# Two chained attention layers on eight cores: row tiles of one unit over two banks, fp32 products in one piece, and a new order of stages

## The chip, the cores and the metric

The kernel runs on the 8 cores of one Trainium2 chip, as one program in which each core works on its own half of one image. The metric is the device time in microseconds (us) of the slowest core. Lower is better.

## The reference

Input `x` is 4 x 256 x 64 x 64; n is the 4096 positions of an image.

```python
# layer 0
q = einsum('dc,bcn->bdn', q_weight, xf); k = einsum('dc,bcn->bdn', k_weight, xf)
v = einsum('oc,bcn->bon', v_weight, xf)
attn = softmax(einsum('bdi,bdj->bij', q, k), axis=-1)
x = gamma0 * einsum('bcj,bij->bci', v, attn) + x
# layer 1
f, g, h = (einsum('bcn,oc->bon', xf, w) + b for w, b in ((wf, bf), (wg, bg), (wh, bh)))
attn = softmax(einsum('bcq,bck->bqk', f, g), axis=-1)
x0 = einsum('bck,bqk->bcq', h, attn)
out = (einsum('bcn,oc->bon', x0, wv) + bv) * gamma1 + x
```

D is 32 channels for q, k, f, g and h. Both softmaxes are taken over 4096 keys, with the row's maximum subtracted.

## The kernel before, in words

**Units.** A core owns 2048 of an image's 4096 positions, four blocks of 512 queries: units 0 to 3. For layer 1 it also needs g and h of the other 2048 positions. It computes these itself from layer 0's attention (units 4 to 7, "other units", with products of 128 columns `u` in place of the 256 of x). Layer 1's own four blocks are units 8 to 11; 12 stands for unit 8's maximum taken again once its last keys are there.

**Prologue** (PE's loop over the 8 blocks of positions in the order ARRIVAL, L792 to L806). `project_qk` (L529) makes q and k of block i + 2 in fp32, ACT and DVE split them into a high and a low part and stack them (`stack_hi`, `stack_lo`), POOL copies. `project_u` (L542) makes 16 small products of `u`; `row_tile` (L565) makes four tiles of unit 0's scores. With `U_LATE = 2` the u products stand ahead of the row tiles in blocks 0 to 5 and behind them in the last two.

**Row tiles.** A row tile is 128 queries by 512 keys. PE writes it to a PSUM bank, DVE takes the negated maximum of each row (`rowmax`, L1031), and in layer 0 ACT writes the exponentials back in place and sums them (`rowsum`, L863: one activation and a read of the accumulator). Then the bank is free. The first 32 tiles (unit 0) use four banks, all later ones alternate between the two banks of `mx` (`row_bank`, `row_before`). `maximum`, `weights` and `factor` turn the eight partial maxima and sums of each row into the softmax's maximum and factor.

**Steps of layer 0** (256 of them, t; a step is one unit and 128 keys; from t = 20 on own and other units alternate). On PE: `scores` of step t + 5, the row tiles planned here (for own units half of them ahead and half between the two channel halves of the sums), the stages planned here, then `sums` (six matmuls for an own unit, two for another). On ACT: the exponentials of t + 5, a share of the roundings `hi` of t + 4, row sums, stages. On DVE: row maxima, `split` of t + 4, stages. On POOL: `p_lo` (L507), and until t = 18 the splits of x (L442, L444). The letters of SPLITS say for each step which engines make the high and the low part.

**Stages** stand at planned steps (`plan`, L119; the list `js` in L173 and L178): after a unit's last step come `take_sums` (DVE), `values0` and `values1` (PE, fp32 products with w_v), `residual` (DVE), `project1` (PE: f, g and h; `fold1` for other units), then g_hi, f_hi, h_keep (ACT), g_lo, f_lo (DVE), `turn_h` (PE) and `h_take` (ACT). `product` (L558) runs an fp32 product's last matmul in two pieces, 448 and `TAIL` = 64 columns.

**Layer 1** has 64 steps w of 256 keys, 16 per block. ACT's exponential of a step covers 1024 elements in two banks (L934). POOL adds the two halves (L516, ring of six), DVE adds two such sums where a group has one in `DOUBLED` (L1118), and PE sums a whole group of steps at its end (`sums1`, L703) in rounds: three products with h (L723) and one with ones (L729) side by side. `groups_of` (L85) cuts a block into groups. Row tiles of units 9 to 11 are spread over steps by WROWS; they need maxima alone.

Of the kernel before, what the change touches and what calls it, by code (L numbers as in the profile page):

```python
# [31 lines left out]
P = 128  # L32
# [24 lines left out]
U_LATE = 2  # L57
TAIL = 64
# [7 lines left out]
WROWS = ((0, 9), (9, 25), (26, 41))  # L66
# [6 lines left out]
Q_STACKS = ((22, 25, 28), (70, 73, 76), (134, 137, 140))  # L73
# [158 lines left out]
ROWS0 = NBLK * SUB * NBLK  # L232
assert all((unit < LAYER1) == (k < ROWS0) for k, (unit, s, c) in enumerate(ROWS))


def last_row(unit):
# [3 lines left out]
    if unit == AGAIN:  # L240
# [7 lines left out]
SPLITS = ("caaccccccccccccccccccadaccccccccccccccacaccaccabccbbbdccbcacccac"  # L248
          "ccdbacaccccaacccaaccbccaacbbacccacaccccccccccbaaccacacccacaccccc"
          "ccccacaaaccccaacccccccacacccacccacccccccacccacacccacbccdccacccad"  # L250
          "cccaawaaaaaaaadacaadbccaaacdbabbaadacacabdcaaaabadcdcaadacaaaaaa")
# [8 lines left out]
def build(nc, x, xt, w_all, w_fgh, w_v, w_vn, w_o, gamma, b_fgh, b_o, out):  # L260
    with ExitStack() as ctx:
# [69 lines left out]
        mx, acc, aux = psum("mx", 2), psum("acc"), psum("aux")  # L331
        wide = [st, acc_own]
        first_banks = [mx[:, 0, :], mx[:, 1, :], acc[:, 0, :], aux[:, 0, :]]

        def row_bank(k):
            return first_banks[k % 4] if k < FIRST_ROWS else mx[:, k % 2, :]

        def row_before(k):

            if k < FIRST_ROWS:  # L340
                return k - 4
            return FIRST_ROWS - 4 + k % 2 if k < FIRST_ROWS + 2 else k - 2
# [177 lines left out]
        def _(eng):  # L520
# [37 lines left out]
            def product(to, weights, moving, start, stop):  # L558

                if not stop:  # L560
                    return eng.matmul(to, weights, moving, start=start, stop=False, skip_group_check=True)
                eng.matmul(to[:, :-TAIL], weights, moving[:, :-TAIL], start=start, stop=True, skip_group_check=True)  # L562
                return eng.matmul(to[:, -TAIL:], weights, moving[:, -TAIL:], start=start, stop=True, skip_group_check=True)

            def row_tile(k):  # L565
                unit, s, c = ROWS[k]
                if k >= 4:
                    before = row_before(k)
                    if before < ROWS0:
                        eng.wait_ge(rowsum_ok, before + 1)  # L570
                    else:
                        eng.wait_ge(rowmax_ok, before + 1)
# [39 lines left out]
            def sums(t, rows):  # L612
# [35 lines left out]
            def values(unit, c):  # L648
# [3 lines left out]
                for k in range(CT):  # L652
                    mm = product(values_bank(unit, c), w_v_sb[:, k, c * P:(c + 1) * P], y[:, k, :],
                                 start=(k == 0), stop=(k == CT - 1))
                mm.then_inc(v_psum, 1)

            def project1(unit):
                take_aux(h_rows_ok, stacked(unit), fg_ok, fg_steps(stacked(unit)))
                eng.wait_ge(x1_ok, CT * (unit + 1))
                for k in range(CT):  # L660
                    mm = product(aux[0:3 * D, 0, :], w_fgh_sb[:, k, :], x_own[:, k, at(unit)],
                                 start=(k == 0), stop=(k == CT - 1))
                mm.then_inc(fgh_psum, 1)

            def fold1(unit):
                take_aux(h_rows_ok, stacked(unit), fg_ok, fg_steps(stacked(unit)))
                eng.wait_ge(gsum_ok, 2 * (unit - NOWN + 1) - (unit == NBLK - 1))
                if unit == NBLK - 1:
                    eng.matmul(aux[0:3 * D, 0, :], fold[0:2 * D, :], gh0[:, at(unit - NOWN)], start=True, stop=False,
                               skip_group_check=True)  # L670
                product(aux[0:3 * D, 0, :], fold[:, :], y[:, 0, :], start=(unit < NBLK - 1), stop=True)\
                    .then_inc(fgh_psum, 1)
# [89 lines left out]
            def widen(unit, c, to=None):  # L762
# [4 lines left out]
                product(to, w_o_sb[:, c * P:(c + 1) * P], x0n[:, :], start=True, stop=True).then_inc(o_psum, 1)  # L767
# [24 lines left out]
            for i in range(NBLK):  # L792
# [7 lines left out]
                for s in range(SUB if i < NBLK - U_LATE else 0):  # L800
                    project_u(i, s)
# [3 lines left out]
                for s in range(SUB if i >= NBLK - U_LATE else 0):  # L805
# [39 lines left out]
        def _(eng):  # L845
# [24 lines left out]
            def weights(unit):  # L870
                kind, idx = kind_of(unit)
                eng.wait_ge(nm_step[kind], 4 * idx + 1)
                for s in range(SUB):
                    ins = eng.activation(wgt[:, kind, s, :], negmax[:, kind, s, :], ACT.Exp, scale=-1.0,
# [123 lines left out]
        def _(eng):  # L998
# [32 lines left out]
            def rowmax(k):  # L1031
                unit, s, c = ROWS[k]
                eng.wait_ge(rows_psum, k + 1)
                eng.tensor_reduce(negmax[:, maxima_of(unit), s, c:c + 1], row_bank(k), AX.X, ALU.max, negate=True)\  # L1034
                   .then_inc(rowmax_ok, 1)

            def maximum(unit):
# [4 lines left out]
                over = NBLK - 1 if unit == LAYER1 else NBLK  # L1042
# [12 lines left out]
            def factor(unit):  # L1055
                kind, idx = kind_of(unit)
                eng.wait_ge(wgt_ok[kind], idx + 1)
                eng.tensor_tensor(wl[:, kind, :, :], wgt[:, kind, :, :], lpart[:, kind, :, :], ALU.mult)\
                   .then_inc(l_step[kind], 1)
                eng.wait_ge(l_step[kind], 3 * idx + 1)  # L1060
                eng.tensor_reduce(lsum[:, kind, :], wl[:, kind, :, :], AX.X, ALU.add).then_inc(l_step[kind], 1)
# [199 lines left out]
```

## Time and profile before

| what | us |
|---|---|
| median of 3 runs (629.8 to 633.32) | 631.95 |
| the profiled execution | 628.66 |
| its span on core 4, the slowest (the cores: 623.7 to 626.9) | 626.9 |
| PE busy, of the span | 593.5 (95%) |
| ACT busy | 474.9 (76%) |
| DVE busy | 452.5 (72%) |
| POOL busy | 423.1 (67%) |

The profiled execution's time holds its span and what lies around it. Durations below are of that execution. A busy PE counts matmuls that overlap in its pipeline, so its share is read together with the distance from one matmul to the next. The chain that ended last runs through PE for 69% of the span, through DVE for 11% and ACT for 9%.

### The profile page before, as it was taken

How to read it: one execution, taken by the hardware profiler on the slowest of the kernel's cores; microseconds unless marked ns; L12 is line 12 of the kernel's file. 1: busy time of each engine (PE TensorE's matmuls, PEld its weight loads, DVE VectorE, ACT ScalarE, POOL GpSimd, SP SyncE). 2: the span in 40 equal slices, each digit the busy share in tenths (PEclk: the TensorE clock that was granted, in tenths of full speed). 3: DMA queues.
4: the chain of work that ended last, by engine and by line, in shares of the span. 5: the costliest groups of instructions: out<-in, count | busy, mean ns of one | idle time of the engine just before them, and what ended most of it. 6: DMA issues, size and time to landing. Idle time of an engine off the chain costs nothing.

```text
span 626.9 us, 8026 instructions; the slowest of 8 cores (623.7 to 626.9 us)
## 1 busy us (share of the span) xinstructions
PE 593.5 (95%) x2616; PEld 398.2 (64%) x2616; DVE 452.5 (72%) x763; ACT 474.9 (76%) x1036; POOL 423.1 (67%) x349
## 2 busy tenths in 40 slices
PE   8998889999999999999999999999989999999896
PEld 4775567677757768776777776777756444444342
DVE  1887887977787778767778878368668687877543
ACT  3887889999799999879989977968658545444661
POOL 3179877984468867767987856666639646446693
PEclk9997999999999999999999999899999889999999
DMA  8910000000000000000000000000000000000001
GB/s 247 308 44 1 0 2 0 1 1 1 0 2 0 1 2 1 1 1 0 1 2 0 1 1 1 0 2 1 2 0 2 0 0 1 18 17 1 35 18 51
DMA packets 5034, 11.96 MB, mean 19 GB/s; under 512 B 800, under 2 KB 1152, under 8 KB 4480
## 3 DMA queue, kind: packets, MB, share of 16 engines
q1 hardware_dynamic: 4992, 11.44, 5.6%
q8 instruction: 21, 0.34, 0.2%
q14 instruction: 21, 0.17, 0.1%
HBM read 9.34 MB, written 2.10 MB: 18 GB/s over the span
## 4 chain that ended last, share of the span: by engine, by line
PE 69%; DVE 11%; ACT 9%; POOL 5%; issue 4%; DMA 1%; POOLq 0%; SPq 0%; ACTq 0%
PE mx L581 12%; PE acc_own L629 7%; PE st L609 7%; PE acc_own L630 7%; PE acc_own L631 7%; DVE negmax L1034 6%; PE acc L723 5%; PE acc L644 4%; ACT mx L867 4%; PE acc L645 3%; POOL s L516 2%; PE aux L562 2%; ACT e_t L901 2%; PE st L699 2%; PE acc_own L552 2%
## 5 line engine op out<-in xcount | busy, mean ns | idle before, releaser
L507 POOL TENSOR_TENSOR p_lo<-e_t,p_hi 128x512 fp32r<-128x512 f32 x225 | 288.3, 1301 | 115.3 <-DVE p_hi L1067 79.7
L1034 DVE TENSOR_REDUCE negmax<-mx 128x1 f32<-128x512 f32 x368 | 248.5, 687 | 119.7 <-PE mx L581 118.2
L867 ACT ACTIVATE mx<-mx,negmax 128x512 f32<-128x512 f32 x240 | 160.5, 669 | 41.2 <-DVE negmax L1034 39.2
L901 ACT ACTIVATE e_t<-st 128x512 f32<-128x512 f32 x256 | 154.1, 603 | 24.1 <-PE st L609 23.0
L581 PE MATMUL mx<-k_stack,q_stack 96*128 96x512 f32 x368 | 150.5, 424 | 10.8 <-ACT mx L867 8.8
L516 POOL TENSOR_TENSOR s<-e 128x512 f32<-128x512 f32 x64 | 82.8, 1322 | 47.9 <-PE acc L729 47.0
L1067 DVE TENSOR_REDUCE p_hi<-e_t 128x512 fp32r<-128x512 f32 x159 | 107.5, 677 | 4.5 <-ACT e_t L901 4.5
L609 PE MATMUL st<-q_stack,k_stack 98*128 98x512 f32 x256 | 104.7, 410 | 4.6 <-ACT e_t L901 3.6
L581 PEld LDWEIGHTS mx<-k_stack,q_stack 96*128 96x128 f32 x368 | 68.9, 192 | 63.1 <-ACT mx L867 27.9
L629 PE MATMUL acc_own<-p_hi,xt_hi 128*128 128x512 f32 x256 | 104.8, 410 | 1.1 <-DVE y L1090 1.0
L630 PE MATMUL acc_own<-p_hi,xt_lo 128*128 128x512 f32 x256 | 101.7, 397 | 0.0
L631 PE MATMUL acc_own<-p_lo,xt_hi 128*128 128x512 f32 x256 | 101.6, 397 | 0.0
L609 PEld LDWEIGHTS st<-q_stack,k_stack 98*128 98x128 f32 x256 | 48.5, 190 | 22.4 <-ACT e_t L901 9.4
L906 ACT ACTIVATE p_hi<-e_t 128x512 fp32r<-128x512 f32 x96 | 61.6, 641 | 0.1
L934 ACT ACTIVATE e<-st 128x1024 f32<-128x1024 f32 x32 | 32.8, 1024 | 34.2 <-PE st L699 33.7
L629 PEld LDWEIGHTS acc_own<-p_hi,xt_hi 128*128 128x128 f32 x256 | 49.2, 192 | 11.5 <-POOL p_lo L507 2.6
L631 PEld LDWEIGHTS acc_own<-p_lo,xt_hi 128*128 128x128 f32 x256 | 48.5, 189 | 11.8
L630 PEld LDWEIGHTS acc_own<-p_hi,xt_lo 128*128 128x128 f32 x256 | 49.3, 192 | 10.4
L644 PE MATMUL acc<-p_hi,u_st 128*128 128x512 f32 x127 | 52.3, 412 | 0.9 <-DVE y L1094 0.6
L645 PE MATMUL acc<-p_lo,u_st 128*128 128x512 f32 x127 | 50.0, 394 | 0.0
L867 ACT ACTIVATION_READ_ACCUMULATOR mx<-mx,negmax 128x1 f32 x240 | 49.8, 207 | 0.0
L729 PE MATMUL acc<-s,ones 128*32 128x512 f32 x90 | 47.1, 622 | 0.1
(166 smaller groups left out, 638.9 us busy)
## 6 DMA issues: line engine op xcount, KB each, us to landing
xt_raw<-in_xt SPq DMA_DIRECT2D x4, 1024.0 KB, 18.2
x_own<-in_x SPq DMA_DIRECT2D x4, 512.0 KB, 9.8
x_oth<-in_x SPq DMA_DIRECT2D x4, 512.0 KB, 10.7
out<-y SPq DMA_DIRECT2D x8, 256.0 KB, 2.5
w_vn_sb<-in_w_vn SPq DMA_DIRECT2D x1, 256.0 KB, 6.2
w_v_sb<-in_w_v SPq DMA_DIRECT2D x1, 256.0 KB, 17.4
w_all_sb<-in_w_all SPq DMA_DIRECT2D x1, 224.0 KB, 3.1
w_fgh_sb<-in_w_fgh SPq DMA_DIRECT2D x1, 96.0 KB, 7.8
```

The costliest lines, as they stand in the source:

```text
L507: eng.tensor_tensor(p_lo[:, t % RING, :], e_t[:, t % RING, :], p_hi[:, t % RING, :].bitcast(F32), ALU.subtract).then_inc(lo_ok["pool"], 1)
L516: eng.tensor_tensor(s2[:, w % SRING, :], e1[:, w % WRING, 0:QB], e1[:, w % WRING, QB:2 * QB], ALU.add)\
L581: eng.matmul(row_bank(k), qs[0:STACK, block_at * QB + s * P:block_at * QB + (s + 1) * P], keys[0:STACK, at(c)], start=True, stop=True).the ...
L609: eng.matmul(st[:, t % 2, :], ks[0:KROWS, j * P:(j + 1) * P], qs[0:KROWS, at(unit)], start=True, stop=True).then_inc(st_psum, 1)
L629: eng.matmul(acc_own[:, c, :], x_hi, hi, start=(j == 0), stop=False)
L630: eng.matmul(acc_own[:, c, :], x_lo, hi, start=False, stop=False)
L631: mm = eng.matmul(acc_own[:, c, :], x_hi, lo, start=False, stop=(j == KT - 1))
L644: eng.matmul(acc[:, 0, :], u_st[:, j, :], hi, start=(j == 0), stop=False)
L867: eng.activation(row_bank(k), row_bank(k), ACT.Exp, bias=negmax[:, kind, s, c:c + 1], accum_out=lpart[:, kind, s, c:c + 1]).then_inc(rowsu ...
L901: eng.activation(e_t[:, t % RING, :], st[:, t % 2, :], ACT.Exp).then_inc(exp_ok, 1)
L1034: eng.tensor_reduce(negmax[:, maxima_of(unit), s, c:c + 1], row_bank(k), AX.X, ALU.max, negate=True)\
L1067: return eng.tensor_reduce(out, in_, AX.X, ALU.max)
```

## The change

- **Row tiles of unit 4** (the first other unit, steps 0 to 12): two chunks of 512 keys go to two banks, `mx` or acc with aux, as one tile. PE still issues 32 matmuls; DVE takes 16 maxima over both banks and ACT 16 sums of 1024 elements. Four partial maxima per row are left instead of eight. PE waits for the last of these tiles before the other unit's sums use acc and before the next use of aux.
- **fp32 products whole**: `product` goes; each of its callers issues one matmul of 512 columns.
- **u's products behind the row tiles** in all eight blocks of the prologue.
- **The plan**: `project1` of units 0 to 2 at their successor's step 8 instead of 6, `turn_h` of units 4 to 6 at step 8 instead of 5, for unit 3 `values1` a step later and `turn_h` at step 20 instead of 23; other groups and row slots in layer 1; `finish0` a step earlier; one of POOL's stackings of q (`Q_STACKS`) a step earlier; ten letters of SPLITS.

```diff
-U_LATE = 2
-TAIL = 64
-WROWS = ((0, 9), (9, 25), (26, 41))
+WROWS = ((0, 9), (9, 23), (23, 41))
-Q_STACKS = ((22, 25, 28), (70, 73, 76), (134, 137, 140))
+Q_STACKS = ((22, 25, 28), (70, 73, 76), (134, 136, 140))
...
-    cuts = {0: [0, 3, 6, 10, SECOND, NW], NOWN - 4: [0, 3, 6, 9, 11, 14, NW]}.get(i, [0, 3, 6, 9, 12, NW])
+    cuts = {0: [0, 3, 5, 10, SECOND, NW], NOWN - 1: [0, 3, 6, 8, 10, 14, NW]}.get(i, [0, 4, 6, 9, 12, NW])
...
+def by_pair(unit):
+    return [(unit, s, c) for s in range(SUB) for c in range(NBLK // 2)]
+def parts_of(unit):
+    return NBLK // 2 if unit == NOWN else NBLK
-plan_maximum(NOWN, spread(by_query(NOWN), [SLOT[0, j] for j in range(SKEW - 7)], ROWS_AT))
+plan_maximum(NOWN, spread(by_pair(NOWN), [SLOT[0, j] for j in range(SKEW - 7)], ROWS_AT))
...
-            after, js = (unit + 1, (2, 4, 6, 19)) if p + 1 < NOWN else (NBLK - 1, (12, 12, 13, 23))
+            after, js = (unit + 1, (2, 4, 8, 19)) if p + 1 < NOWN else (NBLK - 1, (12, 13, 13, 20))
-            after, js = unit + 1, (0, 1, 1, 5)
+            after, js = unit + 1, (0, 0, 1, 8)
...
-    for stage, after in (("invert_l", 1), ("normalise", 3), ("finish0", 5), ("finish1", 9)):
+    for stage, after in (("invert_l", 1), ("normalise", 3), ("finish0", 4), ("finish1", 9)):
...
+def banks_of(k):
+    if k < FIRST_ROWS:
+        return (k % 4,)
+    if ROWS[k][0] == NOWN:
+        return (0, 1) if k % 2 == 0 else (2, 3)
+    return (k % 2,)
...
-        mx, acc, aux = psum("mx", 2), psum("acc"), psum("aux")
+        mx, rest = psum("mx", 2), psum("rest", 2)
+        acc, aux = rest[:, 0:1, :], rest[:, 1:2, :]
...
-                    mm = product(st[0:rows, i % 2, :], w_all_sb[:, k, cols], x_of(n)[:, k, :],
-                                 start=(k == 0), stop=(k == CT - 1))
+                    mm = eng.matmul(st[0:rows, i % 2, :], w_all_sb[:, k, cols], x_of(n)[:, k, :],
+                                    start=(k == 0), stop=(k == CT - 1))
...
+                if unit == NOWN:
+                    for half in range(2):
+                        mm = eng.matmul(row_bank(k)[:, half, :], qs[0:STACK, block_at * QB + s * P:block_at * QB + (s + 1) * P],
+                                        keys[0:STACK, at(2 * c + half)], start=True, stop=True)
+                    mm.then_inc(rows_psum, 1)
+                    if k == LAST_ON_AUX:
+                        aux_read.append((rowsum_ok, k + 1))
+                    return
...
+                    if j == 0 and unit == NOWN:
+                        eng.wait_ge(rowsum_ok, LAST_ON_ACC + 1)
...
-                for s in range(SUB if i < NBLK - U_LATE else 0):
-                    project_u(i, s)
                 for s in range(SUB):
                     row_tile(k)
                     k += 1
-                for s in range(SUB if i >= NBLK - U_LATE else 0):
+                for s in range(SUB):
                     project_u(i, s)
...
-                eng.tensor_reduce(negmax[:, maxima_of(unit), s, c:c + 1], row_bank(k), AX.X, ALU.max, negate=True)\
+                eng.tensor_reduce(negmax[:, maxima_of(unit), s, c:c + 1], row_bank(k), AX.X if unit != NOWN else AX.XY,
+                                  ALU.max, negate=True)\
```

## Rows read from the trace of the kernel before

**Rows 1.** Cores: us from first to last instruction, mean granted clock.
```profile
core 0: 623.7 us, clock 0.994
...
core 4: 626.9 us, clock 0.986
```

**Rows 2.** Windows: start:end, length, busy us (instructions) per engine, granted clock, DMA.
```profile
core 4: us, PE busy (x) PEld busy (x) DVE busy (x) ACT busy (x) POOL busy (x), PEclk, DMA share, GB/s
...
54.40:91.60 37.20, 33.13 (x122) 23.50 (x123) 28.88 (x48) 31.00 (x80) 31.77 (x30) 0.93 0.00 1
91.60:130.00 38.40, 37.57 (x157) 27.24 (x156) 32.79 (x58) 35.49 (x91) 33.46 (x28) 1.00 0.00 1
...
484.00:597.00 113.00, 106.69 (x525) 47.86 (x523) 81.23 (x135) 57.41 (x64) 65.04 (x52) 0.97 0.03 10
```

**Rows 3.** Waits from 54.4 to 91.6: us in total, times, longest.
```profile
POOL p_lo L507 <- DVE p_hi L1067: 5.5, 7, 1.0
...
PE mx L581 <- ACT mx L867: 4.1, 7, 0.7
```

**Rows 4.** Timeline of PE, steps 3 and 4: start us, us, instruction, idle before.
```profile
64.85 0.39 PE L609 MATMUL st<-q_stack,k_stack 98*128 98x512 f32 x1
...
66.94 0.40 PE L609 MATMUL st<-q_stack,k_stack 98*128 98x512 f32 x1
...
69.19 0.50 PE L581 MATMUL mx<-k_stack,q_stack 96*128 96x512 f32 x1 [0.67 <-ACT mx L867]
...
70.22 0.40 PE L609 MATMUL st<-q_stack,k_stack 98*128 98x512 f32 x1
```

**Rows 5.** Groups by form, whole span: count, busy us, mean ns, idle before.
```profile
L1034 DVE TENSOR_REDUCE negmax<-mx 128x1 f32<-128x512 f32 x368 | 248.5, 687 | 119.7 <-PE mx L581 118.2
L867 ACT ACTIVATE mx<-mx,negmax 128x512 f32<-128x512 f32 x240 | 160.5, 669 | 41.2 <-DVE negmax L1034 39.2
...
L1067 DVE TENSOR_REDUCE p_hi<-e_t 128x512 fp32r<-128x512 f32 x159 | 107.5, 677 | 4.5 <-ACT e_t L901 4.5
...
L867 ACT ACTIVATION_READ_ACCUMULATOR mx<-mx,negmax 128x1 f32 x240 | 49.8, 207 | 0.0
...
L934 ACT ACTIVATE e<-st 128x1024 f32<-128x1024 f32 x32 | 32.8, 1024 | 34.2 <-PE st L699 33.7 <-POOL s L516 0.3
...
L1067 DVE TENSOR_REDUCE u_st<-acc_own 128x256 fp32r<-128x256 f32 x4 | 1.7, 414 | 0.0
```

**Rows 6.** Chain that ended last, in the prologue: start us, us, what.
```profile
17.03 0.86 PE st L561 x2
...
23.35 1.79 PE acc_own L552 x16
```

**Rows 7.** Timeline of DVE at the prologue's end.
```profile
45.86 1.29 DVE L1034 TENSOR_REDUCE negmax<-mx 128x1 f32<-128x512 f32 x2 [0.85 <-PE mx L581]
...
48.38 0.19 DVE L1044 TENSOR_REDUCE nm_parts<-negmax 128x4 f32<-128x32 f32 x1
```

**Rows 8.** Timeline of PE around one fp32 product in two pieces.
```profile
584.60 0.92 PE L562 MATMUL aux<-x0n,w_o_sb 96*128 96x448 f32 x2
...
585.50 0.71 PE L699 MATMUL acc_own<-q_stack,k_stack 98*128 98x512 f32 x2
```

**Rows 9.** Waits of PE from 130 to 456.
```profile
PE mx L581 <- ACT mx L867: 4.3, 12, 1.0
```

**Rows 10.** Timeline of PE in layer 1: half rounds of sums.
```profile
589.05 0.60 PE L723 MATMUL acc<-e,h_st 128*32 128x512 f32 x3
...
589.49 0.60 PE L723 MATMUL acc<-e,h_st 128*32 128x512 f32 x3
...
589.91 0.60 PE L723 MATMUL acc<-e,h_st 128*32 128x512 f32 x3
```

**Rows 11.** Timeline of POOL and DVE late in layer 1.
```profile
549.71 3.74 POOL L516 TENSOR_TENSOR s<-e 128x512 f32<-128x512 f32 x3 [1.80 <-PE acc L729]
...
599.31 16.84 POOL L516 TENSOR_TENSOR s<-e 128x512 f32<-128x512 f32 x12
...
616.18 0.69 DVE L1118 TENSOR_TENSOR s<-s 128x512 f32<-128x512 f32 x1 [2.56 <-POOL s L516]
```

More of the change, by code:

```diff
@@ L231, with rows_before @@
 ROWS = by_chunk(0, ARRIVAL) + [row for at in ROWS_AT + WROWS_AT for row in at]
-ROWS0 = NBLK * SUB * NBLK
+ROWS0 = NBLK * SUB * NBLK - SUB * NBLK // 2
 assert all((unit < LAYER1) == (k < ROWS0) for k, (unit, s, c) in enumerate(ROWS))
+def banks_of(k):
[4 more added lines that the diff above has]
+    return (k % 2,)
+def rows_before():
+    last, before = {}, []
+    for k in range(len(ROWS)):
+        before.append(max([last.get(bank, -1) for bank in banks_of(k)]))
+        for bank in banks_of(k):
+            last[bank] = k
+    return before, last[2], last[3]
+BEFORE, LAST_ON_ACC, LAST_ON_AUX = rows_before()
 def last_row(unit):
@@ L247 @@
 WAYS = {"a": ("act", "pool"), "b": ("act", "dve"), "c": ("dve", "pool"), "d": ("dve", "dve"), "w": ("whole", "whole")}
[L248 to L251, printed above, removed]
+SPLITS = ("acaccccccccccccccccccadaccccccccccccccacaccaccabccbbbdccbcacccac"
+          "ccdbacccaccaacccaacccbcaacbbacccacaccccccccccbaaccacacccacadcccc"
+          "ccccacaaacccdaacccccccacacccacccacccccccbcccacacccacbccdccacccad"
+          "cccaawaaaaaaaadacaadbccaaacdbabdaadacacabdcaaaabadcdcaadacaaaaaa")
 HI, LO = zip(*(WAYS[way] for way in SPLITS))
@@ L330, in build @@
         st, acc_own = psum("st", 2), psum("acc_own", 2)
-        mx, acc, aux = psum("mx", 2), psum("acc"), psum("aux")
+        mx, rest = psum("mx", 2), psum("rest", 2)
+        acc, aux = rest[:, 0:1, :], rest[:, 1:2, :]
         wide = [st, acc_own]
-        first_banks = [mx[:, 0, :], mx[:, 1, :], acc[:, 0, :], aux[:, 0, :]]
+        banks = [mx[:, 0, :], mx[:, 1, :], acc[:, 0, :], aux[:, 0, :]]
         def row_bank(k):
[L336 to L342, printed above, removed]
+            first = banks_of(k)[0]
+            return banks[first] if len(banks_of(k)) == 1 else mx[:, :, :] if first == 0 else rest[:, :, :]
         def values_bank(unit, c):
@@ L556, in project_u @@
                     mm.then_inc(u_psum, 1)
[L558 to L563, printed above, removed]
             def row_tile(k):
                 unit, s, c = ROWS[k]
[L567 to L572, printed above, removed]
+                before = BEFORE[k]
+                if before >= ROWS0:
+                    eng.wait_ge(rowmax_ok, before + 1)
+                elif before >= 0:
+                    eng.wait_ge(rowsum_ok, before + 1)
                 layer1 = unit >= LAYER1
@@ L652, in values @@
                 for k in range(CT):
-                    mm = product(values_bank(unit, c), w_v_sb[:, k, c * P:(c + 1) * P], y[:, k, :],
-                                 start=(k == 0), stop=(k == CT - 1))
+                    mm = eng.matmul(values_bank(unit, c), w_v_sb[:, k, c * P:(c + 1) * P], y[:, k, :],
+                                    start=(k == 0), stop=(k == CT - 1))
                 mm.then_inc(v_psum, 1)
@@ L660, in project1 @@
                 for k in range(CT):
-                    mm = product(aux[0:3 * D, 0, :], w_fgh_sb[:, k, :], x_own[:, k, at(unit)],
-                                 start=(k == 0), stop=(k == CT - 1))
+                    mm = eng.matmul(aux[0:3 * D, 0, :], w_fgh_sb[:, k, :], x_own[:, k, at(unit)],
+                                    start=(k == 0), stop=(k == CT - 1))
                 mm.then_inc(fgh_psum, 1)
@@ L668, in fold1 @@
                 if unit == NBLK - 1:
[L669 to L672, printed above, removed]
+                    eng.matmul(aux[0:3 * D, 0, :], fold[0:2 * D, :], gh0[:, at(unit - NOWN)], start=True, stop=False)
+                eng.matmul(aux[0:3 * D, 0, :], fold[:, :], y[:, 0, :], start=(unit < NBLK - 1), stop=True)\
+                   .then_inc(fgh_psum, 1)
             def turn_h(unit):
@@ L766, in widen @@
                 eng.wait_ge(x0_ok, unit - LAYER1 + 1)
-                product(to, w_o_sb[:, c * P:(c + 1) * P], x0n[:, :], start=True, stop=True).then_inc(o_psum, 1)
+                eng.matmul(to, w_o_sb[:, c * P:(c + 1) * P], x0n[:, :], start=True, stop=True).then_inc(o_psum, 1)
             stages = {"turn_max": turn_max, "turn_factor": turn_factor, "project1": project1, "fold1": fold1,
@@ L873, in weights @@
                 for s in range(SUB):
-                    ins = eng.activation(wgt[:, kind, s, :], negmax[:, kind, s, :], ACT.Exp, scale=-1.0,
+                    ins = eng.activation(wgt[:, kind, s, 0:parts_of(unit)], negmax[:, kind, s, 0:parts_of(unit)],
+                                         ACT.Exp, scale=-1.0,
                                          bias=nm_parts[:, kind, s, 0:1])
@@ L1041, in maximum @@
                 hi, lo = nm_cols[:, kind, :, STACK:STACK + 1], nm_cols[:, kind, :, STACK + 1:KROWS]
-                over = NBLK - 1 if unit == LAYER1 else NBLK
+                over = NBLK - 1 if unit == LAYER1 else parts_of(unit)
                 eng.wait_ge(rowmax_ok, last_row(unit) + 1)
@@ L1056, in factor @@
                 kind, idx = kind_of(unit)
+                n = parts_of(unit)
                 eng.wait_ge(wgt_ok[kind], idx + 1)
-                eng.tensor_tensor(wl[:, kind, :, :], wgt[:, kind, :, :], lpart[:, kind, :, :], ALU.mult)\
+                eng.tensor_tensor(wl[:, kind, :, 0:n], wgt[:, kind, :, 0:n], lpart[:, kind, :, 0:n], ALU.mult)\
                    .then_inc(l_step[kind], 1)
                 eng.wait_ge(l_step[kind], 3 * idx + 1)
-                eng.tensor_reduce(lsum[:, kind, :], wl[:, kind, :, :], AX.X, ALU.add).then_inc(l_step[kind], 1)
+                eng.tensor_reduce(lsum[:, kind, :], wl[:, kind, :, 0:n], AX.X, ALU.add).then_inc(l_step[kind], 1)
                 eng.wait_ge(l_step[kind], 3 * idx + 2)
```

## The prediction, made before the change was run

> **What bounds the kernel now.** I read the cores first: cores 0 and 4, the first and the last to end, lie 3.2 us apart, and the page is that of the last one, core 4, at a mean granted clock of 0.986 [rows 1]. So one core's trace speaks for all. Then the windows by stage [rows 2]: TensorE (PE) is the fullest engine nearly everywhere, but not equally. In the first 13 steps after the prologue (54.4 to 91.6 us) DVE, ACT and POOL are busy 28.9, 31.0 and 31.8 of 37.2 us and none of them is full, while PE issues 122 matmuls. The stage's waits [rows 3] name the reason: PE waits 4.1 us for ACT, for the two row banks, and POOL waits 5.5 us for work that DVE hands on late. The timeline of PE shows it step by step [rows 4]. From one score matmul (L609) to the next is a step: step 3, with nine matmuls and two row tiles, takes 2.09 us, thus 0.233 us a matmul; step 4, with ten matmuls and three row tiles, takes 3.28 us, and its third row tile (69.19) stands behind ACT's exponential of a tile two places back. A row tile is PE, then DVE's maximum, then ACT's sum, then the bank is free, and with two banks PE can't get far enough ahead.
>
> The sum of this stage: 123 matmuls at 0.233 us are 28.7 us. The granted clock is 0.93 there [rows 2], which is 5.2 us at half of it (the lower of the two levels, after PE stood idle at the end of the prologue), so 2.6 us more: 31.3. The other 5.9 us are waits (the list names 4.1 of them for PE itself; weight loads ahead of row tiles stand for the rest).
>
> **The change, part by part** (against this execution's own 628.66 us).
>
> *Row tiles of unit 4 in pairs.* It takes away 32 maxima and 32 sums and adds 16 of 1024 elements, on two pairs of banks (mx; acc with aux); the matmuls stay 32. No row shows a maximum over two banks. DVE's single-source reduction takes 677 ns for 512 elements and 414 for 256 [rows 5], 1.03 ns per element, so I take 687 + 526 = 1213 ns; two separate ones, 1374, are the upper end. ACT's exponential of 1024 elements from two banks stands in the trace with 1024 ns, against 669 for the row's 512, each with a 207 ns read of the sum behind it [rows 5]; I take 1.09 with the sum, upper end 1.34. One link is then 0.47 (two matmuls) + 0.17 (until they land, 0.40 less 0.233) + 1.21 + 1.09 + 0.2 + hops of some 0.1 = 3.2 us, for a bank pair that is wanted again two pairs later. Ten of the 13 steps hold one pair: two steps are 4.2 us, no wait. Steps 0, 4 and 8 hold two, and there the second pair is wanted 2.6 us after its bank's last use: some 0.6 of wait each, 1.8 in all. So 5.9 - 1.8 = **-4.1 us**; ends -5.9 (no wait left) and -2.5 (the upper prices, 1.1 of wait each). The stage would take 33 us. Its engines still fit: DVE 28.9 - 22.0 + 19.4 = 26.3, ACT 31.0 - 32 x 0.87 + 16 x 1.30 = 24.0, and POOL, whose work doesn't change, is the next one late with 31.8.
>
> *The steps after it (91.6 to 130).* 157 matmuls at 0.233 are 36.6 of 38.4 us [rows 2]; the 1.8 of waits come behind POOL's long fill and late halves of ACT. ACT and DVE arrive there less behind: **-0.5**, ends 0 and -1.8.
>
> *u's products behind the row tiles, in six blocks.* A block's 16 products take 1.79 us on the chain, right ahead of its row tiles [rows 6]. PE is the bound until the last projection, and its work stays; but DVE and ACT get the row tiles of blocks 0 to 5 that much sooner, and once the projections are done they set the end: DVE runs from block to block with only 0.85 us of wait until the maximum at 48.38 [rows 7]. I take **-1.4** (1.79 less some 0.4 that DVE needs for u's split between blocks 4 and 5); ends 0 and -1.8. POOL's splits there start from the same projections' copies and move along.
>
> *Wide fp32 products whole.* 32 calls lose one matmul pair of 64 columns. On the chain two fp32 matmuls of 512 columns take 0.86 us [rows 6]; 448 and 64 take 585.50 - 584.60 = 0.90 [rows 8]. 0.04 x 32 = 1.3, of which a quarter lies where PE waits anyway: **-1.0**; ends 0 and -1.6.
>
> *The plan in layer 0.* project1 of units 0 to 2 stands four steps later and turn_h of units 4 to 6 six steps later; values1 of unit 3 one step later, its turn_h three earlier; ten letters of the split change engines. No work is added. What is queued behind project1's followers is rows: g_lo and f_lo put 2.8 us on DVE and g_hi, f_hi, h_keep 2.0 on ACT, and PE then waits for row banks: 4.3 us in 12 places between 130 and 456 us [rows 9]. Four steps later the same load meets the same rows, only nearer to the block's maximum. For unit 3 a score and a pair of sums go from behind values1 to ahead of it, so project1 waits for the last residual with 0.7 us less beside it. I take **+0.5**; ends -4.3 (all those waits go) and +4.3 (as much again).
>
> *The plan in layer 1.* The groups of sums become 13, 12, 12 and 13 rounds instead of 12, 11, 11 and 11: five more, at two half rounds of 0.43 us each [rows 10]. The doublings on DVE become 14 instead of 19. In the first three blocks (484 to 597) that is 3 x 0.86 = 2.6 us more on PE, and three doublings of 0.69 [rows 11], 2.1 us, less on DVE. PE is busy 106.7 of 113 us there and DVE 81.2 [rows 2], so PE's side counts more: **+1.5**, ends -2.1 and +2.6. The row tiles of units 10 and 11 are spread over the same steps without the old gap, at no cost: DVE covers them. In the last block POOL sets the pace: 12 adds take 16.84 us where three alone take 3.74 [rows 11]. The 1.9 us of difference belong to four doublings beside them, of which two go: -0.9. The very last doubling (616.18) stands between POOL's last add and PE's last sum; the last group has none now: -0.7. Together **-1.6**; ends 0 and -2.5; the two further rounds are hidden under POOL.
>
> Sum: -4.1 - 0.5 - 1.4 - 1.0 + 0.5 + 1.5 - 1.6 = **-6.6 us**, 622.1 us on the profiled execution's 628.66. That one lies 3.3 us under the median shown, 631.95, so I put the forecast at 631.95 - 6.6 = **625.3 us**. About 0.5% (3.2 us) is what a measurement of this kernel can tell from no change.
>
> **The rivals.**
>
> *The plan gives it back.* Layer 1's rounds cost their full 2.6 and the waits behind project1 double (+4.3): -6.6 + 1.1 + 3.8 = -1.7, **630.3 us**. For it: PE is the fullest engine in both places. Against it: DVE, which loses work, is what PE's row tiles wait for.
>
> *More waits go than I take.* The stage loses all 5.9 us, the steps after it all 1.8, project1's waits vanish: -6.6 - 1.8 - 1.3 - 4.8 = -14.5, **617.5 us**. For it: the later start of g_lo and f_lo gives DVE four more steps to recover from the residuals. Against it: three double steps remain.
>
> *Slower: the longer link holds PE at every pair.* Place: the bank wait ahead of the row tile's matmuls. If the two pairs don't interleave, because DVE and ACT stand in order behind a split or an exponential of the next tiles, PE sits out what a link (3.2) is longer than a step (2.1): 16 x 1.1 = 17.6 us of waits against 5.9 now. That is +11.7 where I put -4.1, so +9.2 in all, **641.1 us**. The stage gets slower than before from 0.37 us of wait per pair, the whole kernel from 0.78. Against it: two links' worth of banks, and DVE and ACT with 7 and 9 us free in the stage. The Trainium skill ("Perfetto Trace Analysis", Optimizing Scalar/DVE Operations) states a rule for just this state: where Scalar and Vector aren't saturated but cause bubbles on other engines, breaking instructions up may let the work complete sooner, and the change does the opposite. Its premise holds in this trace, as the stage's busy times show; that its outcome holds too no run here shows yet.
>
> **How the numbers follow.** The forecast (faster by 3.2 to 12 us) gets 0.66, the plan giving it back 0.18, more waits gone 0.08, the longer link 0.08. So faster by over 0.5%: 0.66 + 0.08 = 0.74; within 0.5%: 0.18; slower: 0.08. The range leaves out the longer link and most of the last third of the larger gain, and takes in the ends of the plan's terms and of the run's own spread: **618.5 to 631.0 us**. The case of no change lies inside it at its upper edge.
>
> **What would show it.** Right: the stage of steps 0 to 12 at about 33 us, PE's wait for ACT's row sums there under 2 us; 16 maxima of 1024 elements at 1.2 us each; the first score 1.4 us earlier; fp32 products 0.86 us apart; between 484 and 597 no more than 2 us longer; the last block's adds at 1.3 us and no doubling behind the last one. Wrong: PE waits at every pair of that stage; PE waits longer than 4.3 us for row sums between 130 and 456; layer 1 longer by over 3 us, or its POOL chain starting later by what the rounds add; a stretch at the lower clock that the kernel before doesn't have, which at half rate would cost half its length.

## The result, and the profile after

The kernel after takes 623.4 us (median of 4 runs, 622.8 to 625.5) against 632.3 (4 runs, 629.8 to 633.3): ratio 0.987, 95% interval 0.983 to 0.991, about 8 us faster. The forecast was 625.3 in a range of 618.5 to 631.0. The profiled execution took 623.6 us (before: 628.66).

The cores of the kernel after [rows 1]:

```profile
core 0: 617.8 us, clock 0.994
...
core 6: 621.5 us, clock 0.986
```

The metric is the slowest of eight cores, and what makes a core slow here is mostly its clock: cores of one execution lie 4 us apart, and those at 0.994 are the short ones. So two measures stand beside each other below: the ratio, which holds the unluckiest core, and the mean span over all cores and executions, which averages that out. By it the kernel after gains 626.4 - 619.5 = 6.9 us. The 626.4 are the kernel before beside the first four experiments, not beside the kernel after; the profiled executions of the two alone give 625.2 - 619.4 = 5.8. Executions in which a die fell to a lower clock are left out of ratios and mean spans; in the last four experiments one die had it throughout, with the kernel before too, so they are compared on cores 4 to 7 (without one execution of after_four in which these fell as well) and have no ratio.

Nearly the same stages by windows of the kernel after, core 6 [rows 2]:

```profile
53.80:86.40 32.60, 31.50 (x125) 24.82 (x125) 27.02 (x32) 25.72 (x49) 31.03 (x30) 0.93 0.00 1
86.40:124.00 37.60, 36.21 (x152) 26.18 (x151) 32.48 (x57) 34.87 (x89) 33.12 (x27) 1.00 0.00 1
...
480.00:591.00 111.00, 104.31 (x518) 46.69 (x516) 77.56 (x131) 56.62 (x62) 64.71 (x51) 0.98 0.03 10
```

The first window takes 32.6 us instead of 37.2 with the same granted clock; ACT is busy 25.7 instead of 31.0, POOL the same 31. It holds three matmuls more than the 122 of before, and the second five fewer than 157, so the second window's 37.6 against 38.4 is no gain. Cut at the weight loads of the scores, steps 0 to 12 take 32.2 us on this core (37.3 on core 4 before), and steps 13 to 32 take 38.8 (before 38.3). PE's waits in the first window, three in all, where 4.1 us stood for ACT's sums alone [rows 3]:

```profile
PE rest L600 <- ACT rest L891: 0.7, 1, 0.7
PE mx L600 <- ACT mx L891: 0.4, 1, 0.4
PE st L634 <- ACT e_t L926: 0.2, 1, 0.2
```

The instructions over two banks, which no row of before showed [rows 5]:

```profile
L1059 DVE TENSOR_REDUCE negmax<-rest 128x1 f32<-128x1024 f32 x8 | 9.8, 1224 | 2.7 <-PE rest L600 2.6
...
L891 ACT ACTIVATE mx<-mx,negmax 128x1024 f32<-128x1024 f32 x8 | 8.7, 1089 | 4.5 <-DVE negmax L1059 4.5
```

The maximum of 1024 elements takes 1.22 us (1.21 was the estimate), the exponential 1.09, with a read of the sum of some 0.2 behind it.

PE in the double step 4 [rows 4]: the second pair stands 0.44 us behind ACT, where three single tiles had made the step 3.28 us long. The step still takes 67.98 - 64.69 = 3.29:

```profile
64.69 0.40 PE L634 MATMUL st<-q_stack,k_stack 98*128 98x512 f32 x1
64.93 0.64 PE L600 MATMUL rest<-k_stack,q_stack 96*128 96x512 f32 x2
...
66.71 0.73 PE L600 MATMUL mx<-k_stack,q_stack 96*128 96x512 f32 x2 [0.44 <-ACT mx L891]
...
67.98 0.39 PE L634 MATMUL st<-q_stack,k_stack 98*128 98x512 f32 x1
```

So the gain lies in steps 2, 6 and 10: with one pair each takes 2.11 us without a wait, where three single tiles took 3.28 to 3.78. Two things differ there, the banks and the spread of the tiles (four in steps 0, 4 and 8 and two in each of the others, instead of three and two by turns); four_banks, below, keeps the old spread.

The table gives the stages on a core that keeps its clock (in steps 0 to 12 no core does, and the smallest have 0.94 or 0.95): for each stage the smallest of the eight cores, between the starts of the weight loads of two steps' scores or of two exponentials (for the prologue the median, since the arrival of x differs by core). Kernels with one part of the change are named by their experiments.

| stage, us | before | after | one part alone |
|---|---|---|---|
| to the first score | 51.2 | 50.0 | u_late 50.2, whole 51.2 |
| steps 0 to 12 | 36.5 | 31.7 | pairs 31.9, four_banks 30.3 |
| steps 13 to 19 | 15.6 | 16.1 | pairs 16.1, four_banks 15.7 |
| steps 20 to 139 | 199.3 | 200.1 | whole 198.6, plan0 200.7 |
| step 140 to the first exponential of layer 1 | 175.2 | 174.2 | whole 174.6, plan0 174.9 |
| layer 1, block 0 | 35.2 | 36.4 | plan1 36.5 |
| blocks 1 and 2 | 68.3 | 66.9 | plan1 67.3, whole 67.9 |
| block 3 to its last exponential | 23.7 | 25.2 | plan1 25.3, whole 23.5 |
| from there to the end | 14.4 | 13.1 | plan1 13.3, whole 14.7 |

### The profile page after: what moved, and what is told of

Same layout as the page of the kernel before. It is cut to its first block, busy times and chain, and to the rows that moved or that the text cites. A ratio compares the mean times of both kernels' runs of the same rounds, so it can differ in the third digit from the quotient of the medians.

```text
span 621.5 us, 7861 instructions; the slowest of 8 cores (617.1 to 621.5 us)
## 1 busy us (share of the span) xinstructions
PE 589.6 (95%) x2562; PEld 394.7 (63%) x2562; DVE 447.7 (72%) x746; ACT 469.9 (76%) x1003; POOL 418.6 (67%) x346
## 4 chain that ended last, share of the span: by engine, by line
PE 75%; DVE 9%; ACT 8%; issue 4%; POOL 2%; DMA 1%; SPq 0%; POOLq 0%; ACTq 0%
PE mx L606 11%; PE acc_own L654 8%; PE st L634 8%; PE acc_own L655 7%; PE rest L749 7%; PE acc_own L656 7%; DVE negmax L1059 5%; PE rest L671 4%; PE rest L672 4%; PE st L725 2%; PE acc_own L725 2%; ACT mx L891 2%; PE st L563 2%; PE acc_own L577 2%; ACT e_t L926 2%
## 5 line engine op out<-in xcount | busy, mean ns | idle before, releaser
L532 POOL TENSOR_TENSOR p_lo<-e_t,p_hi 128x512 fp32r<-128x512 f32 x222 | 284.7, 1301 | 115.3 <-DVE p_hi L1094 77.0
L1059 DVE TENSOR_REDUCE negmax<-mx 128x1 f32<-128x512 f32 (+1 forms) x344 | 236.1, 699 | 110.0 <-PE mx L606 105.0
L891 ACT ACTIVATE mx<-mx,negmax 128x512 f32<-128x512 f32 (+1 forms) x216 | 147.8, 684 | 36.4 <-DVE negmax L1059 34.9
L926 ACT ACTIVATE e_t<-st 128x512 f32<-128x512 f32 x256 | 153.7, 603 | 24.4 <-PE st L634 23.7
L606 PE MATMUL mx<-k_stack,q_stack 96*128 96x512 f32 x336 | 136.4, 424 | 8.3 <-ACT mx L891 6.4
L606 PEld LDWEIGHTS mx<-k_stack,q_stack 96*128 96x128 f32 x336 | 63.0, 190 | 53.7 <-ACT mx L891 19.7
L654 PEld LDWEIGHTS acc_own<-p_hi,xt_hi 128*128 128x128 f32 x256 | 49.1, 192 | 14.6 <-POOL p_lo L532 3.6
L959 ACT ACTIVATE e<-acc_own 128x1024 f32<-128x1024 f32 x32 | 32.8, 1024 | 29.9 <-PE acc_own L725 29.6
L671 PE MATMUL rest<-p_hi,u_st 128*128 128x512 f32 x127 | 54.0, 425 | 0.9 <-DVE y L1121 0.6
L749 PE MATMUL rest<-e,h_st 128*32 128x512 f32 x256 | 50.5, 611 | 0.0
L755 PE MATMUL rest<-s,ones 128*32 128x512 f32 x100 | 50.4, 612 | 0.0
L672 PE MATMUL rest<-p_lo,u_st 128*128 128x512 f32 x127 | 50.2, 395 | 0.0
## 6 DMA issues: line engine op xcount, KB each, us to landing
x_own<-in_x SPq DMA_DIRECT2D x4, 512.0 KB, 10.1
w_v_sb<-in_w_v SPq DMA_DIRECT2D x1, 256.0 KB, 16.7
```

The costliest lines, as they stand in the source:

```text
L532: eng.tensor_tensor(p_lo[:, t % RING, :], e_t[:, t % RING, :], p_hi[:, t % RING, :].bitcast(F32), ALU.subtract).then_inc(lo_ok["pool"], 1)
L654: eng.matmul(acc_own[:, c, :], x_hi, hi, start=(j == 0), stop=False)
L749: mm = eng.matmul(acc[place * D:(place + 1) * D, 0, :], h_st[:, (2 * v + half) % KT, :], e1[:, v % WRING, half * QB:(half + 1) * QB], star ...
L891: eng.activation(row_bank(k), row_bank(k), ACT.Exp, bias=negmax[:, kind, s, c:c + 1], accum_out=lpart[:, kind, s, c:c + 1]).then_inc(rowsu ...
L926: eng.activation(e_t[:, t % RING, :], st[:, t % 2, :], ACT.Exp).then_inc(exp_ok, 1)
```

## The experiments

| kernel | us, median | ratio to before, 95% | mean span |
|---|---|---|---|
| before (first four / next four runs) | 631.6 / 630.1 | 1 | 626.4 / 626.3 |
| pairs | 625.6 | 0.992 [0.989, 0.995] | 621.9 |
| u_late | 628.4 | 0.997 [0.995, 0.999] | 625.2 |
| whole | 627.1 | 0.994 [0.991, 0.996] | 623.9 |
| plan1 | 633.7 | 1.003 [1.001, 1.005] | 627.1 |
| four_banks | 626.1 | 0.994 [0.992, 0.996] | 621.5 |
| plan0 | 633.1 | 1.004 [1.002, 1.006] | 627.3 |
| no_plan | 622.4 | 0.987 [0.985, 0.990] | 618.8 |
| mix1 | 622.8 | 0.989 [0.986, 0.991] | 618.6 |

On cores 4 to 7 of the last chip (mean span): before 626.3, four_all 618.0, after_four 617.8, four_tail 617.0, mix2 615.3.

**pairs**: the kernel before with the new functions `by_pair`, `parts_of`, `banks_of`, `rows_before` and nothing of the rest.

> The kernel before with the pairs of unit 4 alone (two chunks to two banks, one maximum and one sum for each pair); old plan, old order of the prologue, split fp32 products. Theory (the parts add up, each at its own place): the stage of steps 0 to 12 shrinks from 37.5 us to 32.6 as in the kernel after, the steps behind it keep that lead and give back 0.5; in all -4.5 us, ratio about 0.993. Rival 1 (the lead needs the new letters of the split plan and the earlier row tiles of the prologue): the stage ends at 35 us or more and the whole is -2.5 us at most. Rival 2 (the lead lowers waits further on too): -6 us, the whole difference of the two traces.

Measured: -4.5 us of mean span; steps 0 to 12 at 31.9, and 0.5 given back in steps 13 to 19. The first theory holds. Where the 0.5 goes is seen on core 1 of the kernel after: in step 14 PE waits 0.93 us for a bank of unit 1's single tiles, which DVE and ACT reach only behind the last pair and unit 4's maximum; before, it waited 0.41.

**u_late** and **whole**: one line, and one function.

```diff
-U_LATE = 2
+U_LATE = 8
```

> The kernel before with u's products behind the row tiles in all eight blocks and nothing else. Theory: the first score comes 1.1 to 1.4 us earlier on core 0 and the whole is 1.1 to 1.4 us shorter (ratio 0.998). Rival (the earlier score of the kernel after comes from its whole fp32 products in the projections): first score within 0.3 us of before, the whole within 0.3 us.

```diff
-                if not stop:
-                    return eng.matmul(to, weights, moving, start=start, stop=False, skip_group_check=True)
-                eng.matmul(to[:, :-TAIL], ...)
-                return eng.matmul(to[:, -TAIL:], ...)
+                return eng.matmul(to, weights, moving, start=start, stop=stop, skip_group_check=True)
```

> The kernel before with every fp32 product in one matmul of 512 columns and nothing else. Theory: 0.04 us for each of 32 calls, three quarters of it on the path: -1.0 us, of which 0.3 to 0.6 before the first score. Rival (what is saved lies beside other work, since the split served to let the copy behind it start sooner): 0 to +0.5 us in all, no change of the first score.

u_late brings the first score 1.0 us earlier by the median of the cores and -1.3 of mean span: its theory. (On core 0, which it named, the first score stands at 50.6 us in both; single cores of before lie 1.5 us apart.) whole brings -2.5 us of mean span, more than twice the forecast, and nothing ahead of the first score, though seven of the eight products there save PE 0.09 to 0.12 us each: PE does not set that time. Its theory had the place wrong and the price too. The trace shows the price. PE around values0 of unit 0, kernel before, core 0:

```profile
152.09 1.02 PE L561 MATMUL aux<-y,w_v_sb 128*128 128x512 f32 x2
152.96 0.91 PE L562 MATMUL aux<-y,w_v_sb 128*128 128x448 f32 x2
153.71 0.33 PE L563 MATMUL aux<-y,w_v_sb 128*128 128x64 f32 x2
153.84 0.48 PE L629 MATMUL acc_own<-p_hi,xt_hi 128*128 128x512 f32 x1
154.16 0.40 PE L630 MATMUL acc_own<-p_hi,xt_lo 128*128 128x512 f32 x1
```

and the same place in whole:

```profile
152.61 1.88 PE L560 MATMUL aux<-y,w_v_sb 128*128 128x512 f32 x4
153.93 0.80 PE L626 MATMUL acc_own<-p_hi,xt_hi 128*128 128x512 f32 x1
154.56 0.40 PE L627 MATMUL acc_own<-p_hi,xt_lo 128*128 128x512 f32 x1
```

From the product's start to the second matmul behind it: 2.07 us in pieces, 1.95 whole, 0.12 less; the 20 products from there on that can be set side by side save 0.06 to 0.12, most of them 0.09 or more. The next matmul's own start misleads: 1.75 against 1.32, since behind the whole product it starts early and then takes 0.80; behind the pieces it takes 0.48, where the matmul after it takes 0.40.

**plan1** and **plan0**: the plan of one layer alone.

> The kernel before with layer 1's new groups, row slots and finish0 and nothing else. Theory as predicted: blocks 0 to 2 together +1.5 us, the last block with the tail -1.6, sum -0.1. Theory from the trace of the kernel after: block 0 +1.2, block 1 +0.5, block 2 -1.9 (its rows moved out of the way), the last block +1.5 (two more rounds ahead of scores that the exponentials wait for), tail behind the last exponential -1.2 (no doubling there), sum 0.1. Rival: the last block's +1.5 comes from elsewhere in the kernel after (the two banks as one tensor, whole products), and here the last block with its tail gives -1 or more, so the whole is -1.5 us or better.

> The kernel before with layer 0's plan alone (later project1 and turn_h, unit 3's values1 and turn_h, ten letters, one stacking of q). Theory as predicted: +0.5 us, spread over the blocks. Theory from the kernel after less the parts run so far: steps 34 to 76 +0.5, 76 to 100 -0.6, 100 to 140 +1.4, 170 to 204 -0.8, 236 to 250 +0.4, in all +1.0 us. Rival (the new order was chosen for the earlier rows that pairs and whole products give, and helps only with them): here +2 us or more, and the kernel after without the plan is slower than the kernel after.

Each is slower than before, by 0.3 and 0.35%, and in both the theory drawn from the kernel after comes nearest, while the rivals' gain of 1.5 us and loss of 2 us do not come. In plan1 block 0 takes 1.25 more, blocks 1 and 2 together 1.0 less, the last block 1.6 more and the end behind it 1.2 less, as in the kernel after: the +1.5 comes from layer 1's plan itself (four_tail, below, gives 1.1 for the last block's groups alone). What happens there is seen in POOL of before, core 4, and in the kernel after, core 6, POOL and then ACT:

```profile
596.83 19.33 POOL L516 TENSOR_TENSOR s<-e 128x512 f32<-128x512 f32 x14 [1.92 <-PE acc L729]
```

```profile
591.13 15.98 POOL L541 TENSOR_TENSOR s<-e 128x512 f32<-128x512 f32 x12 [1.91 <-PE rest L755]
607.70 1.28 POOL L541 TENSOR_TENSOR s<-e 128x512 f32<-128x512 f32 x1 [0.59 <-PE rest L755]
609.35 1.28 POOL L541 TENSOR_TENSOR s<-e 128x512 f32<-128x512 f32 x1 [0.37 <-ACT e L959]
```

```profile
601.41 1.03 ACT L959 ACTIVATE e<-acc_own 128x1024 f32<-128x1024 f32 x1 [2.08 <-PE acc_own L725]
...
604.40 1.03 ACT L959 ACTIVATE e<-acc_own 128x1024 f32<-128x1024 f32 x1 [1.05 <-PE acc_own L725]
...
608.25 1.02 ACT L959 ACTIVATE e<-acc_own 128x1024 f32<-128x1024 f32 x1 [1.91 <-PE acc_own L725]
```

The rounds stand ahead of the next scores on PE, so ACT waits three times for scores, 5.0 us in all; in before its three waits there are 1.50, 1.50 and 0.42 us (core 0). At the end POOL waits 0.59 and 0.37 us for PE and ACT, while its adds take 15.98 / 12 = 1.33 us each (before 1.40 [rows 11]). So POOL needs 19.5 us for the 14 adds that took 19.3.

The last exponential is a poor place to cut this stage, as POOL works on behind it. Counted from block 3's first exponential, POOL's last add ends at 27.4 to 27.5 us in before, 27.6 in the kernel after and 27.7 in plan1; from there to the end of PE's last sum it is 1.8 us in before, with the doubling between, and 2.0 in the other two, without one, where PE still has rounds queued. So the end is not shorter: the 1.2 us less behind the last exponential come from that exponential's own delay.

In plan0 project1's new place costs 0.5 us after unit 0 and 0.9 after unit 1, and gives 0.8 back after unit 2, whose followers had met unit 7's late rows (one wait of 1.0 us before, 0.4 in plan0). Steps 76 to 99 gain 0.5, and steps 100 to 119 and 236 to 249 lose 0.55 and 0.4; which part of the plan does that was not parted. PE's waits for row sums in steps 120 to 139 on core 0, first before, then plan0:

```profile
PE mx L581 <- ACT mx L867: 1.4, 5, 0.4
```

```profile
PE mx L581 <- ACT mx L867: 2.8, 5, 1.2
```

So what was queued behind project1 now meets the next unit's maximum, as the prediction had it.

**four_banks** takes a pair apart: the two further banks without the joined instructions.

```diff
-    if ROWS[k][0] == NOWN:
-        return (0, 1) if k % 2 == 0 else (2, 3)
+    if k < FIRST_ROWS or ROWS[k][0] == NOWN:
+        return (k % 4,)
```

> The kernel before with unit 4's row tiles on four banks, one chunk of 512 keys each as before (32 maxima, 32 sums), and nothing else. It parts the two things that a pair does. Theory 1 (the two further banks carry the gain, since PE waited for banks): PE runs four tiles ahead, its wait for row sums in steps 0 to 12 falls from 4.1 us to under 1, the stage takes 33.5 us or less against 37.5 before and 32.9 with pairs, in all -4 us. Theory 2 (the joined instructions carry it: ACT 31.0 us busy with single tiles against 24.0 by my estimate with pairs): the stage ends by ACT at 35 us or more, in all -2 us at most.

Theory 1, and more than it said: the stage takes 30.3 us where pairs take 31.9. The stage on core 1 of before, pairs and four_banks (DVE and ACT are the third and fourth busy times, the clock stands behind POOL's):

```profile
55.20:92.69 37.49, 33.36 (x123) 23.80 (x123) 28.90 (x48) 31.00 (x80) 31.73 (x30) 0.92 0.00 1
```

```profile
54.98:87.91 32.93, 31.80 (x122) 25.00 (x123) 26.52 (x32) 25.33 (x49) 30.69 (x30) 0.91 0.00 0
```

```profile
54.77:87.12 32.35, 31.76 (x123) 25.15 (x124) 28.50 (x48) 28.71 (x79) 30.71 (x30) 0.90 0.00 1
```

PE's wait for row sums on this core in four_banks, where before has 4.1 and pairs 0.7 + 0.4; six of the eight cores have none:

```profile
PE rest L607 <- ACT rest L895: 0.6, 1, 0.6
```

ACT is busier with single tiles (28.7 against 25.3) and the stage is shorter all the same: neither engine was the limit, the banks were. A step of three tiles takes 2.34 us with four banks where PE does not wait; with pairs the double steps still take 3.29 and 3.51. The ratios of the two can't be told apart: more of four_banks' cores lose clock later on (mean clock 0.987 against 0.990; in block 0 of layer 1 all eight of the profiled cores have 0.95, two with pairs).

**no_plan** and **mix1**: the kernel after with before's plans; and that with the new row slots and `finish0`, old groups, and 3, 3, 3, 3, 2, 2 in the last block.

> The kernel after with the plan of before in both layers: pairs, u's products behind, whole products. Theory (the three add up): a core that keeps its clock takes 624.3 - 3.9 - 0.8 - 2.0 = 617.6 us and the ratio is about 0.984, better than the kernel after (0.987), since layer 1's new plan alone measured +1.8 us. Rival (they share one wait, PE's for its rows, and the new plan is needed to use the lead): 0.987 or worse.

> The kernel after with layer 0's plan of before, and in layer 1 the new row slots and finish0 with the groups of before, but for the last block's, 3, 3, 3, 3, 2, 2 (no doubling behind POOL's last add). Theory (the new slots give -1.4 us in blocks 1 and 2 and the new groups there cost their two rounds, 1.7 us): blocks 1 and 2 take 68.0 - 1.4 - 1.7 = 65 us, block 0 as before, the last block from its first exponential to its end 38.1 + 0.9 - 1.2 = 37.8; in all some 3 us better than the kernel after without its plan, ratio about 0.980. Rival (the slots need groups of four, whose fewer ends leave PE more slots for rows; with groups of three the rows come late): blocks 1 and 2 no better than 67 us.

no_plan has the shorter cores (618.8 against 619.5) and the same ratio as the kernel after; its first theory's 0.984 did not come, the rival's 0.987 did. Its mean span is 7.5 us under before's, where the three parts alone sum to 8.3; that they share PE's wait, as the rival has it, is not shown. The ends of the traces show one reason why the slowest core is no better. From the last exponential on, six of its eight cores need 16.2 to 16.7 us and two 14.5 to 14.7; in the kernel after all eight need 13.1 to 13.3. Core 0 of no_plan and core 6 of four_tail (the new groups, below) over this end:

```profile
602.10:618.70 16.60, 10.37 (x51) 3.56 (x50) 4.62 (x7) 1.62 (x2) 3.92 (x3) 0.73 0.13 48
```

```profile
600.60:614.00 13.40, 7.39 (x46) 2.52 (x46) 2.46 (x5) 1.62 (x2) 2.42 (x2) 0.99 0.11 40
```

At 0.73 the end holds a long stretch at 1.2 GHz, at 0.99 hardly any; core 1 of no_plan, at 1.00, needs 14.5 us, so some 2 us of the difference are clock. In mix1 blocks 1 and 2 take 67.2 us, not 65: the rival holds, the new slots with the old groups save 0.6 and lose it in block 0 (35.7 against 35.1). Its last block ends no sooner (24.1 and 14.5 us): without the last doubling PE's last sum ends 2.0 us behind POOL's last add, with it 1.8.

**four_all, after_four, four_tail, mix2**: no_plan and the kernel after with single tiles on four banks; four_all with the last block's new groups; and that with project1 late for unit 2 alone.

```diff
-            after, js = (unit + 1, (2, 4, 6, 19)) if p + 1 < NOWN else (NBLK - 1, (12, 12, 13, 23))
+            after, js = (unit + 1, (2, 4, 6 if p < 2 else 8, 19)) if p + 1 < NOWN else (NBLK - 1, (12, 12, 13, 23))
```

> Pairs taken back to single tiles on four banks, in the kernel with whole products, u's products behind and both old plans. Theory (the banks carry the gain and joining the instructions costs): steps 0 to 13 take 30.3 us against 31.9 with pairs, steps 13 to 20 15.7 against 16.1; a core that keeps its clock takes 614.6 us against 616.6, ratio to the kernel before about 0.984. Rival (PE, further ahead, comes to a wait later on, or more of its cores fall to the lower clock): 0.987 as with pairs.

> The kernel after with single tiles of 512 on four banks in place of its pairs, its plan kept. Theory: -2.0 us on a core that keeps its clock, 616.3 against 618.3, ratio about 0.984 against 0.987. Rival (the new plan was set for pairs; the two letters of steps 0 and 1 among it): no difference to the kernel after.

> As four_all, with the last block's groups of the kernel after (3, 3, 2, 2, 4, 2) and nothing else of its plan. It asks what the two further rounds and the missing doubling do at the end. Theory 1 (they pay through PE's clock): from the last exponential to the end 13.1 to 13.3 us on nearly all cores, where the kernels with whole products and old groups show 14.5 on some and 16.2 to 16.7 on most; steps 56 to 63 +1.6; a core that keeps its clock +0.3 us, the slowest core 1 to 1.5 us better than four_all. Theory 2 (as predicted for the last block): -1.6 us on every core. Rival (the rounds are paid in full): +0.3 to +1.6, no help from the clock.

> As four_tail, with project1 of unit 2 alone four steps later, as in the kernel after; units 0 and 1 keep the old place. Theory from the trace of layer 0's plan alone (project1 four steps later cost 0.5 us after unit 0 and 1.0 after unit 1, where it meets the maximum of the next other unit, and gave back 0.8 after unit 2): steps 170 to 204 -0.8 us, the rest as four_tail; ratio 0.982 to 0.983, the best version so far. Rival (unit 2's gain needed the new letters or the late turn_h before it): 170 to 204 unchanged.

On cores 4 to 7 the stage of steps 0 to 12 takes 30.4 us at best in four_all (no_plan 32.0) and 31.1 in after_four (after 31.7); 1.5 and 0.6 less; whether the two new letters or the lower clock (0.92 in after_four there, 0.95 in the kernel after) make the difference stays open. The 2.0 us expected did not come in the spans: four_all has 618.0 where no_plan had 618.8 on cores 4 to 7 of another chip, after_four 617.8 where the kernel after had 619.4. four_tail: 11.2 us from the 57th to the last exponential against 10.1, then 13.1 to 13.3 on six cores and 14.9 to 15.0 on two, where four_all has 14.6 on five and 16.2 to 16.5 on three. So the groups pay 1.1 and get some 1.4 back, whether or not a core falls: 0.2 to 0.3 us in all. Counted as above, POOL's last add ends at 27.0 instead of 27.5 us, since its adds are faster (1.32 us) and it waits only 0.2 between them, and PE's last sum 0.24 us sooner. The mean span is 1.0 lower, but the slowest core is no better (619.2 in both, mean of 7 executions), which theory 1 had asked for. That the new groups keep the clock up is so not shown. mix2's steps 170 to 203 take 55.9 us against 56.7, as its theory has it, and it is the best version by its cores: 615.3 against 626.3, the slowest of the four at 616.5 against 627.3 on average. Its ratio was not measured.

## Why the prediction was right in sum and not in its terms

The mean spans of the parts run alone add up: pairs -4.5, u_late -1.3, whole -2.5, plan1 +0.7, plan0 +1.0, in all -6.6 us, where the kernel after measured -6.9 (-5.8 by the two profiled executions) and the prediction had summed -6.6. That the sum fits so well is luck: its terms missed in both directions.

- *Row tiles in pairs, -4.1*: right in mechanism and nearly in size (-4.6 for the stage). The duration estimates held (1.21 and 1.22 us), waits stayed at the double steps alone (1.1 us, forecast 1.8), and the rival of a wait at every pair (641 us) did not come. The reason given, the banks, is shown by four_banks. Joining the tiles, which the prediction took as harmless, costs 0.6 to 1.6 us of it against single tiles on the same four banks.
- *The steps after it, -0.5*: wrong in sign, +0.5. The trace puts it at the prediction's own link: the last pair holds DVE and ACT longer, and the next unit's tiles, back on two banks, wait for them (0.93 us against 0.41).
- *u's products behind, -1.4*: right, -1.0 to -1.3.
- *fp32 products whole, -1.0*: mis-sized, beyond its own bound of -1.6. The prediction set 0.90 us for two pieces [rows 8] against 0.86 for one [rows 6]; the 0.90 ends at the start of the next matmul, which stands too early behind a short piece, as above. To the second matmul behind it a product saves about 0.11, nearly three times 0.04.
- *The plan in layer 0, +0.5*: right in mechanism, about +1.0. One of the prediction's own signs of being wrong came: PE waits longer than 4.3 us for row sums in this stretch. In the kernel after, core 6 from 124 to 450 us:

```profile
PE mx L606 <- ACT mx L891: 5.5, 11, 1.1
```

- *The plan in layer 1, first three blocks, +1.5*: mis-sized, +0.3 in plan1 (block 0 +1.25, blocks 1 and 2 -1.0). The row slots were put at no cost and no gain; mix1 shows 0.6 of gain in blocks 1 and 2 and 0.6 of loss in block 0 from them with `finish0`.
- *The last block, -1.6*: wrong, +0.2 in the kernel after and +0.4 in plan1. Two steps failed. "The two further rounds are hidden under POOL": they are on PE, ahead of the scores from which POOL's input comes, and POOL waits 1.0 us; its adds did become 0.9 us shorter in all, as forecast, and the waits took that back. And the -0.7 for the very last doubling did not come: from POOL's last add to the end of PE's last sum it is 2.0 us without it and 1.8 with it. In four_tail, with the same groups in the last block alone, POOL waits only 0.2 us and 0.24 us are left of the gain; which other part of layer 1's plan makes POOL wait stays open.

The prediction's rival that the plan gives the gain back was partly true: both plans cost by themselves, 1.7 us of mean span of the 8.3 that the other three parts give alone. Taken out of the kernel after, in no_plan, they are worth 0.7 us of mean span and nothing in the ratio.

The Trainium skill ("Perfetto Trace Analysis", Optimizing Scalar/DVE Operations) says that breaking instructions up may let work complete sooner where unsaturated Scalar and Vector engines cause bubbles on others. That spoke against the change, and the trace agrees where the banks are equal: single tiles on four banks end the stage at 30.3 us, pairs at 31.9. The change was faster all the same, since it brought banks. The same page (Optimization Strategy) takes bubbles that repeat on the engine that should be full as a possible sign of too little SBUF or PSUM for the next tile; here they did, and two further banks took 6.2 of 36.5 us away.

## What to carry to other kernels

A change that joins instructions and adds buffers does two things: give the buffers alone a run before crediting the joining. Two prices are to be compared by the same measure, best from one start to a matmul two or three places behind the disputed one. Work that is said to hide under the slowest engine must be followed to what feeds that engine: rounds on PE ahead of the scores made POOL wait two engines later. And a stage is to be cut where the engine that paces it is done: cut at the last exponential, the end seemed 1.2 us shorter; cut at POOL's last add, it was 0.2 longer.

## What the runs showed of the hardware beyond the expected

- A piece of 64 columns at the end of an fp32 product is dear. The piece of 448 takes 153.71 - 152.96 = 0.75 us, which is its share of the 152.96 - 152.09 = 0.87 that 512 columns take. From the piece of 64 to the second matmul behind it are 154.16 - 153.71 = 0.45 us; less the 0.23 of the matmul between, that piece takes 0.22 by estimate, twice its share of 0.11. So cutting the product costs PE about 0.11 us each time.
- Cores of one run differ by stretches at the lower clock, and where they fall goes with the kernel: at the end, six of eight cores of no_plan and of whole, none of the kernel after, in one profiled execution of each. This is as large as the smaller terms: some 1.9 us lie between the cores of no_plan that fall there (0.72 to 0.77 of granted clock) and the two that don't (1.00).
